# Two attentions in a two-layer transformer: two heads to an output slot, value products by chunk, four row groups

## The chip, the cores and the metric

One core of a Trainium2 chip runs the kernel. The metric is the time of one execution in microseconds. A core has TensorE (PE; its weight loads are shown as PEld), VectorE (DVE), ScalarE (ACT), GpSimd (POOL) and SyncE (SP). Each takes its own list of instructions strictly in order and waits on semaphores.

## The reference, cut to what matters

There are 32 sequences of 256 tokens with 128 features, and two layers. A layer is an attention with 16 heads of 8 features and then a mixture of experts with 2 of 8 experts for each token. Both are wrapped in a layer norm with a shift and a scale for each sequence.

```python
# layer 0
q = rms_norm(q); k = rms_norm(k)
scores = tanh(q @ k.T / sqrt(8) / 50) * 50
y = softmax(where(causal, scores, -inf)) @ v;   x = x + ga * (y @ w_o.T)
# layer 1
att = q @ k.T / sqrt(8)
y = softmax(where(causal, att, -inf)) @ v;      x = x + ga * (y @ w_proj)
# after each: h = layernorm(x) * (1 + cb) + sb, a router, two experts, x = x + gb * ...
```

In layer 0 the cap keeps the exponent small and no maximum is subtracted. In layer 1 a maximum of each row has to be found first.

## The kernel before, in words

Every engine runs the same sequence of steps, `steps(eng, step)`. In step b an engine calls `stage(n, work)`, which does `work` for sequence b+n, in the order in which the stages are written. This hand-written order of each engine, with the semaphores, is the whole schedule. So seven steps are in flight: `front` (normalized input) for b+3, projections for b+2, preparation of queries and keys for b+1, scores and softmax for b, output and residual for b-1, second norm for b-2, router for b-3.

The 16 heads' scores are cut into six chunks of 128x1024: three kinds for each half of the heads. Kinds 0 and 1 hold four heads each (first 128 keys against 256 queries), kind 2 the second 128 keys of all eight heads. PSUM banks 0 to 3 hold two chunks in turn. ScalarE takes tanh (line 690) and exp (692), in layer 1 exp alone (694). GpSimd zeroes what the causal mask forbids (482, `mask`). TensorE multiplies with the values when all three masks of a half are done (959, 961, `values`): a head's output takes a slot of 32 columns, so eight heads fill one PSUM bank, and ScalarE copies it out twice a step (699).

Layer 0 scores (`scores_by_rows`, 880 and 883) use float32 products on two groups of 32 rows. Mean squares of q and k come from VectorE (1247, 1249), and all roots of a step from one chain of small VectorE instructions (1177 to 1183, `step_roots`). These roots also serve the norm of b+3 (`front_norm`, 1204) and of b-2 (`back_norm`), which GpSimd scales and shifts (`front` 463, 464; `back` 496, 497). The router (998) waits for `copy_h2` (709) on ScalarE.

Layer 1 splits q and k into three bf16 pieces in slots of 64 columns (`split`, `fill_q`, `fill_k`), transposes them, forms maxima scores (921, with the mask added by 923) in two PSUM banks in turn, reduces them on VectorE (1308, 1310, twelve times), writes the negated maxima into the slot and transposes again (`transposed_qm`). GpSimd also gathers and adds the experts' outputs of layer 0 there (`gather_y`, `combine_y`).

## Time and profile before

| | us |
|---|---|
| median of 3 runs (lowest, highest) | 2413.88 (2409.6, 2420.38) |
| the profiled execution, its own time | 2415.43 |
| its span, first to last instruction | 2413.6 |
| PE / DVE / ACT / POOL busy in the span | 1846.2 / 1485.4 / 1287.3 / 1262.0 |

The page's second part cuts the span into 40 slices of 60 us. The first attention fills slices 2 to 10 and the second slices 18 to 31. The two expert stages are seen by their DMA traffic (117 to 209 GB/s), and between attention and experts lie the routing stages, in which VectorE is busiest and TensorE's granted clock is low. A busy time sums over stages, so it doesn't say by itself what a stage waits for.

### The profile page before, as it was taken

The page shows a single profiled execution, that of the slowest core. Times are in us where ns is not written, and L with a number is a line of the kernel's source. Part 1 is how long each engine was busy: PE and PEld are TensorE (multiplying, and loading weights), DVE is VectorE, ACT ScalarE, POOL GpSimd, SP SyncE. Part 2 cuts the span into 40 slices and gives each one's busy share as a digit, 9 for nine tenths or more (in the row PEclk, how much of TensorE's full clock was granted, in tenths as well). Part 3 has the DMA queues.
Part 4 walks back from the last instruction along what each step waited for, and adds up shares of the span by engine and source line. Part 5 has one row for each costly group of instructions (what it writes and reads, how often), then busy time and mean ns, then how long its engine had stood idle before and what let it go on. Part 6 is the DMA issues. An engine that isn't in the chain of part 4 may idle for free.

```text
span 2413.6 us, 53494 instructions
## 1 busy us (share of the span) xinstructions
PE 1846.2 (76%) x16508; PEld 1389.6 (58%) x16508; DVE 1485.4 (62%) x4429; ACT 1287.3 (53%) x2219; POOL 1262.0 (52%) x1622
## 2 busy tenths in 40 slices
PE   3888988886469999567777777877777259999980
PEld 1666666664158888445555555555555128888770
DVE  5666666666931212268888888888887863333326
ACT  2989888894432222146565566556565243333326
POOL 3555555554044444356656665665643026777770
PEclk7999999997579999779999999999999559999995
DMA  2110111110046666310111110110100035666657
GB/s 51 33 41 29 39 36 32 39 27 16 0 117 183 190 188 182 90 32 24 35 31 27 34 30 26 35 30 26 33 18 18 5 98 170 189 200 194 186 147 209
DMA packets 134092, 186.42 MB, mean 77 GB/s; under 512 B 22619, under 2 KB 106847, under 8 KB 134000
## 3 DMA queue, kind: packets, MB, share of 16 engines
q1 hardware_dynamic: 107568, 145.66, 19.6%
q0 software_dynamic: 17728, 35.43, 6.5%
q10 hardware_dynamic: 8704, 4.20, 0.6%
q8 instruction: 47, 0.77, 0.1%
q14 instruction: 45, 0.37, 0.1%
HBM read 154.73 MB, written 31.39 MB: 77 GB/s over the span
## 4 chain that ended last, share of the span: by engine, by line
PE 40%; DVE 21%; issue 13%; ACT 12%; DMA 10%; POOL 3%; ACTq 1%; DVEq 1%; SPq 0%; POOLq 0%
DMA probs_all<-exp 8%; PE ps L1097 7%; ACT tanh L690 5%; PE ps L1121 5%; PE ps L921 4%; PE ps L880 3%; PE ps L1107 3%; PE ps L853 3%; PE ps L894 2%; DVE mxr L1308 2%; PE ps L959 2%; PE ps L923 2%; PE ps L984 2%; ACT KT_all L679 1%; DVE permA L1479 1%
## 5 line engine op out<-in xcount | busy, mean ns | idle before, releaser
L482 POOL TENSOR_SCALAR_AFFINE_SELECT probs_all<-probs_all 128x512 f32<-128x512 f32 (+1 forms) x384 | 304.3, 792 | 470.4 <-ACT probs_all L694 273.7
L1097 PE MATMUL ps<-xT,probs_all 128*128 128x256 f32 x1136 | 281.2, 391 | 43.3 <-DMA probs_all<-exp 27.5
L694 ACT ACTIVATE probs_all<-ps 128x1024 f32<-128x1024 f32 x192 | 192.8, 1022 | 124.8 <-PE ps L939 124.0
L1097 PEld LDWEIGHTS ps<-xT,probs_all 128*128 128x128 f32 x1136 | 206.6, 192 | 82.9 <-issue 38.3
L1507 DVE COPY xT<-ps 128x256 f32<-128x256 f32 x142 | 60.3, 424 | 307.7 <-PE ps L1085 307.7
L921 PE MATMUL ps<-KT_all,QTa 128*128 128x128 bf16 (+1 forms) x1024 | 194.9, 263 | 67.1 <-DVE KT_all L1300 29.1
L690 ACT ACTIVATE tanh<-ps 128x1024 f32<-128x1024 f32 x192 | 195.3, 1017 | 39.6 <-PE ps L880 39.6
L1121 PE MATMUL ps<-probs_all,tanh 128*128 128x128 f32 x1704 | 214.0, 275 | 1.8 <-DVE yo L1523 1.2
L1121 PEld LDWEIGHTS ps<-probs_all,tanh 128*128 128x128 f32 x1704 | 207.6, 192 | 6.1 <-issue 1.5
L692 ACT ACTIVATE probs_all<-tanh 128x1024 f32<-128x1024 f32 x192 | 203.0, 1057 | 6.0
L779 ACT ACTIVATE tanh<-ps 128x1024 f32<-128x1024 f32 x71 | 72.7, 1024 | 241.0 <-PE ps L1121 222.7
L1308 DVE TENSOR_REDUCE mxr<-ps 128x2 f32<-128x512 f32 x256 | 165.1, 684 | 30.3 <-PE ps L923 29.8
L921 PEld LDWEIGHTS ps<-KT_all,QTa 128*128 128x128 bf16 x1024 | 100.3, 101 | 138.6 <-DVE mxr L1308 48.2
L923 PE MATMUL ps<-causal,identb 128*128 128x128 bf16 x1024 | 180.1, 229 | 0.0
L583 POOL DMA_INDIRECT xg<-h_dram,idx x142 | 136.5, 962 | 80.9 <-POOL idx L579 57.5
L611 POOL DMA_INDIRECT y_dram<-yo,sca_i x142 | 143.4, 1010 | 59.4 <-issue 37.0
L959 PE MATMUL ps<-probs_all,Vx 128*32 128x256 f32 x2048 | 166.2, 397 | 2.0 <-POOL probs_all L482 2.0
L512 POOL DMA_INDIRECT yin<-y_dram,yidx x128 | 129.8, 1014 | 56.9 <-issue 30.3
L787 ACT ACTIVATE tanh<-ps,probs_all 128x256 f32<-128x256 f32 x142 | 59.6, 471 | 174.7 <-PE ps L1097 174.7
L880 PE MATMUL ps<-QT,KT_all 32*128 32x256 f32 x1024 | 147.0, 405 | 1.6 <-DVE KT_all L1285 1.6
L1107 PE MATMUL ps<-oT,probs_all 128*128 128x256 f32 x568 | 135.8, 382 | 0.1
L602 POOL DMA_INDIRECT Qx<-h_dram,gat_i x72 | 70.2, 975 | 109.6 <-DVE gat_i L1500 88.0
(227 smaller groups left out, 4330.9 us busy)
## 6 DMA issues: line engine op xcount, KB each, us to landing
probs_all<-exp SPq DMA_DIRECT2D x71, 707.0 KB
probs_all<-exp SPq DMA_DIRECT2D x71, 512.0 KB
modB<-mod_dram SPq DMA_DIRECT2D x64, 192.0 KB, 3.1
y_dram<-yo SPq DMA_DIRECT2D x71, 128.0 KB, 4.0
modF<-mod_dram SPq DMA_DIRECT2D x64, 128.0 KB, 3.3
h_dram<-hB SPq DMA_DIRECT2D x64, 128.0 KB, 2.9
probs_all<-y_dram SPq DMA_DIRECT2D x32, 256.0 KB, 3.8
X<-x SPq DMA_DIRECT2D x32, 128.0 KB, 2.4
```

The source lines that it names most:

```text
L482: nc.gpsimd.affine_select(out=v, in_=v, compare_op=ALU.is_ge, fill=0.0, base=0, pattern=[[0, v.shape[1]], [1, P]], channel_multiplier=-1). ...
L690: nc.scalar.activation(tanh[c % 2][:, :], src, ACT.Tanh, scale=QK_SCALE / SOFTCAP).then_inc(q["tanh_done"], 1)
L692: nc.scalar.activation(dst, tanh[c % 2][:, :], ACT.Exp, scale=SOFTCAP).then_inc(q["exp_done"], 1)
L694: nc.scalar.activation(dst, src, ACT.Exp, scale=QK_SCALE).then_inc(q["exp_done"], 1)
L880: last = nc.tensor.matmul(ps[:, 2 * (c % 2) + i, v * S:(v + 1) * S], KTf[b.parity][rows, 2 * kind + v, 0:P], QTf[b.parity][rows, :], start ...
L921: nc.tensor.matmul(ps[:, bank, col:col + n], QTa[:, g * S + qt * P:g * S + qt * P + P], kv[:, (i * ng + g) * S:(i * ng + g) * S + n], star ...
L923: last = nc.tensor.matmul(ps[:, bank, col + n - P:col + n], identb[:, :], causal[:, :], start=False, stop=True)
L959: nc.tensor.matmul(o, v, pr[:, first:first + S], start=True, stop=False)
L1097: last = nc.tensor.matmul(o[:, f * ST:(f + 1) * ST], we[j.slot(4)][:, f * P:(f + 1) * P], xT[j.phase % 2][:, :], start=True, stop=True)
L1107: last = nc.tensor.matmul(ps[:, 6, g * ST:(g + 1) * ST], we[j.slot(4)][:, at:at + P], hz[j.phase % 2][:, f * ST:(f + 1) * ST], start=f == ...
L1121: last = nc.tensor.matmul(ps[:, bank, s_ * P:(s_ + 1) * P], hid[j.phase % 2][:, h0 + f * ST + s_ * P:h0 + f * ST + (s_ + 1) * P], we[j.slo ...
L1308: ins = V.reduce_max(mxr[:, 0, H + 2 * m:H + 2 * m + 2], bank.rearrange("p (h n) -> p h n", h=2), AX.X)
```

## The change

- Layer 0: `score_pair` computes one kind for both halves at once, on four row groups, into all four banks. ScalarE then does tanh, tanh, exp, exp.
- Both: `values(b, f, kind)` runs once for each chunk; two heads share a 32-column output slot, so all 16 heads fill one bank, which is copied, transposed and divided once a step. `copy_h2` and the router move to the end of the step.
- Layer 1: q and k go as float32 into slots of 16 columns (`copy_slots`), without pieces. `four_groups` issues scores of b on two row groups (banks 0, 1) and maxima scores of b+1 on the other two (banks 2, 3). There are six reductions over two banks each instead of twelve over one. Two copies of queries move from VectorE to ScalarE.
- VectorE's order is new in both layers: in layer 0 `mean_squares` runs for b+2 and stands ahead of the roots; in layer 1 `step_roots` is cut in two, and `front_norm` and `back_norm` stand between the reductions.
- Setup: the modulation's inputs are loaded first, the projection weights in one DMA, and GpSimd rearranges them with 17 copies. Two memsets of KT and, after layer 0, four memsets are gone.

Lines that were removed are left out below, except at the top; blank added lines too.

```diff
-SLOT = (32, 64)
+SLOT = 16
...
-        pieces = sb("pieces", [P, 3, 512], bf16)
-        Qx = sb("Qx", [P, 2 * H * 64], bf16)
-        Kx = sb("Kx", [P, 2 * H * 64], bf16)
+        QKx = sb("QKx", [P, 2 * 2 * 2 * H * SLOT])
+        QKs = QKx[:, :].rearrange("p (i t k h n) -> p i t k h n", i=2, t=2, k=2, h=H)
...
+        MAXIMA = ((1, 0), (1, 1), (0, 0), (0, 1), (0, 2), (1, 2))
...
+                def mask(b, f, kind):
+                    pool.wait_ge(q["exp_done"][f], b.index(3, kind + 1))
+                    v = probs[f][:, kind * 1024:(kind + 1) * 1024]
...
                 def step(b, stage):
                     if l == 0:
+                        stage(0, mask, 0, 0)
+                        stage(0, mask, 1, 0)
                         stage(1, values)
                         stage(3, front)
+                        stage(0, mask, 0, 1)
                         stage(-2, back)
+                        stage(0, mask, 1, 1)
                         stage(-1, residual)
+                        stage(0, mask, 0, 2)
+                        stage(0, mask, 1, 2)
                     else:
                         stage(4, gather_y)
+                        stage(0, mask, 0, 0)
                         stage(1, values)
+                        stage(0, mask, 0, 1)
                         stage(-2, back)
+                        stage(0, mask, 0, 2)
                         stage(3, front)
+                        stage(0, mask, 1, 0)
+                        stage(-1, residual)
+                        stage(0, mask, 1, 1)
                         stage(4, combine_y)
+                        stage(0, mask, 1, 2)
...
+                def capped(b, f, kind):
+                    act.wait_ge(q["score_psum"][f], b.index(3, kind + 1))
+                    wait(act, q["exp_done"][f], b.index(3, kind))
+                    nc.scalar.activation(tanh[f][:, :], ps[:, 2 * f:2 * f + 2, :].rearrange("p a b -> p (a b)"), ACT.Tanh,
+                                         scale=QK_SCALE / SOFTCAP).then_inc(q["tanh_done"][f], 1)
+                def exponential(b, f, kind):
+                    wait(act, q["pv_psum"][f], b.index(3, kind - 2))
+                    dst = probs[f][:, kind * 1024:(kind + 1) * 1024]
                     if l == 0:
...
+                def copy_o(b):
+                    for f in range(2):
+                        act.wait_ge(q["pv_psum"][f], b.index(3, 3))
+                    wait(act, q["ot_psum"], b.index(1, 0))
+                    nc.scalar.activation(oT[0][:, 0:2 * S], ps[:, 6, :], ACT.Copy).then_inc(q["o_ready"], 1)
...
                     if l == 0:
+                        stage(0, capped, 0, 0)
+                        stage(0, capped, 1, 0)
+                        stage(-1, copy_o)
+                        stage(0, exponential, 0, 0)
+                        stage(0, exponential, 1, 0)
                         stage(2, copy_h)
+                        stage(0, capped, 0, 1)
+                        stage(0, capped, 1, 1)
+                        stage(0, exponential, 0, 1)
+                        stage(-1, copy_y)
+                        stage(0, exponential, 1, 1)
                         stage(2, copy_qkv)
+                        stage(0, capped, 0, 2)
+                        stage(0, capped, 1, 2)
+                        stage(0, exponential, 0, 2)
+                        stage(0, exponential, 1, 2)
+                        stage(-3, copy_h2)
+                    else:
+                        stage(0, exponential, 0, 0)
+                        stage(1, copy_qa)
+                        stage(-1, copy_o)
+                        stage(0, exponential, 0, 1)
+                        stage(2, copy_h)
+                        stage(0, exponential, 0, 2)
                         stage(-1, copy_y)
+                        stage(2, copy_slots)
+                        stage(0, exponential, 1, 0)
+                        stage(0, exponential, 1, 1)
+                        stage(0, exponential, 1, 2)
+                        stage(-3, copy_h2)
                         stage(1, copy_qm)
...
+                def score_pair(b, kind):
+                    if kind == 0:
+                        pe.wait_ge(q["qk_ready"], b.index(2, 2))
+                    for f in range(2):
+                        wait(pe, q["tanh_done"][f], b.index(3, kind))
+                    n = 2 if kind < 2 else 4
+                    for v in range(n):
+                        for f in range(2):
+                            for i in range(2):
+                                rows = slice(64 * f + 32 * i, 64 * f + 32 * i + 32)
+                                if kind < 2:
+                                    last = nc.tensor.matmul(ps[:, 2 * f + i, v * S:(v + 1) * S], KTf[b.parity][rows, 2 * kind + v, 0:P],
+                                                            QTf[b.parity][rows, :], start=True, stop=True)
+                                else:
+                                    last = nc.tensor.matmul(ps[:, 2 * f + i, v * P:(v + 1) * P], KTf[b.parity][rows, v, P:S],
+                                                            QTf[b.parity][rows, P:S], start=True, stop=True)
+                            if v == n - 1:
+                                last.then_inc(q["score_psum"][f], 1)
...
+                def four_groups(b, c, m):
+                    x = b.plus(1)
+                    scored, maximal = c is not None and b.exists(), m is not None and x.exists()
+                    if scored:
+                        half, kind = c // 3, c % 3
+                        wait(pe, q["exp_done"][(c + 5) % 6 // 3], b.index(3, kind) if kind > 0 or half == 0 else b.index(3, 3))
+                        if c == 0:
+                            pe.wait_ge(q["qk_ready"], b.index(1, 1))
+                    if maximal:
+                        if m == 0:
+                            pe.wait_ge(q["qa_ready"], x.index(1, 1))
+                            pe.wait_ge(q["k_ready"], x.index(1, 1))
+                        wait(pe, q["max_done"], x.index(6, m))
+                        half_x, kind_x = MAXIMA[m]
+                        n = 2 if kind_x < 2 else 4
+                    for v in range(4):
                         for i in range(2):
+                            if scored and kind < 2 and v < 2:
+                                rows = slice(64 * half + 32 * i, 64 * half + 32 * i + 32)
+                                last = nc.tensor.matmul(ps[:, i, v * S:(v + 1) * S], KTf[b.parity][rows, 2 * kind + v, 0:P],
+                                                        QTm[b.parity][rows, kind * S:(kind + 1) * S], start=True, stop=True)
+                            if scored and kind == 2:
+                                rows = slice(64 * half + 32 * i, 64 * half + 32 * i + 32)
+                                last = nc.tensor.matmul(ps[:, i, v * P:(v + 1) * P], KTf[b.parity][rows, v, P:S],
+                                                        QTm[b.parity][rows, (v // 2) * S + P:(v // 2 + 1) * S], start=True, stop=True)
+                        if scored and i == 1 and v == (1 if kind < 2 else 3):
+                            last.then_inc(q["score_psum"][half], 1)
+                        for i in range(2):
+                            if maximal and kind_x < 2 and v < 2:
+                                rows = slice(64 * half_x + 32 * i, 64 * half_x + 32 * i + 32)
+                                nc.tensor.matmul(ps[:, 2 + i, v * S:(v + 1) * S], QTx[rows, kind_x * S + P:(kind_x + 1) * S],
+                                                 KTf[x.parity][rows, 2 * kind_x + v, :], start=v == 0, stop=False)
+                            if maximal and kind_x == 2:
+                                rows = slice(64 * half_x + 32 * i, 64 * half_x + 32 * i + 32)
+                                nc.tensor.matmul(ps[:, 2 + i, v * P:(v + 1) * P], QTx[rows, (v // 2) * S:(v // 2) * S + P],
+                                                 KTf[x.parity][rows, v, 0:P], start=v == 0, stop=False)
+                    if maximal:
+                        for i in range(2):
+                            diagonal = ps[:, 2 + i, :].rearrange("p (v n) -> p v n", v=n)
+                            last = nc.tensor.matmul(diagonal[:, :, diagonal.shape[2] - P:], identb[:, :],
+                                                    causal[:, :].unsqueeze(1).to_broadcast([P, n, P]), start=False, stop=True)
+                        last.then_inc(q["max_psum"], 1)
...
+                def values(b, f, kind):
+                    pe.wait_ge(q["masked"][f], b.index(3, kind + 1))
+                    if f == 0 and kind == 0:
                         pe.wait_ge(q["v_ready"], b.index(1, 1))
+                        wait(pe, q["o_ready"], b.index(1, 0))
+                    for e in range(2):
+                        for r4 in range(4):
+                            h = 8 * f + 2 * r4 + e
+                            v = Vx[b.parity][:, :, :, :].rearrange("p t h n -> p t (h n)")[:, :, 32 * h - 16 * e:32 * h - 16 * e + 32]
+                            first, second = place(f, e, r4)
+                            o = ps[32 * r4:32 * r4 + 32, 6, f * S:(f + 1) * S]
+                            if kind == e:
+                                last = nc.tensor.matmul(o, v[:, 0, :], probs[f][:, first:first + S], start=f == 0 and kind == 0, stop=False)
+                            if kind == 2:
+                                last = nc.tensor.matmul(o[:, P:S], v[:, 1, :], probs[f][:, second:second + P], start=False,
+                                                        stop=f == 1 and e == 1)
+                    last.then_inc(q["pv_psum"][f], 1)
...
+                        stage(0, score_pair, 0)
+                        stage(-1, values, 0, 2)
+                        stage(-1, values, 1, 2)
+                        stage(1, transposed_qk)
+                        stage(2, transposed_h)
+                        stage(0, score_pair, 1)
+                        stage(-1, transposed_o)
+                        stage(0, values, 0, 0)
+                        stage(0, values, 1, 0)
+                        stage(2, qkv_products, 0)
+                        stage(-1, transposed_y)
+                        stage(2, qkv_products, 1)
+                        stage(0, score_pair, 2)
+                        stage(-1, projection)
+                        stage(0, values, 0, 1)
+                        stage(0, values, 1, 1)
+                        stage(-3, transposed_h2)
                         stage(-3, router_logits)
+                    else:
+                        four_groups(b, 0, None)
+                        stage(1, transposed_q)
+                        stage(-1, values, 1, 2)
+                        four_groups(b, 1, 0)
                         stage(2, transposed_h)
+                        stage(-1, transposed_o)
+                        four_groups(b, 2, 1)
+                        stage(0, values, 0, 0)
+                        stage(2, qkv_products, 0)
                         stage(-1, transposed_y)
+                        stage(2, qkv_products, 1)
+                        four_groups(b, 3, 2)
+                        stage(0, values, 0, 1)
                         stage(-1, projection)
+                        four_groups(b, 4, 3)
+                        stage(0, values, 0, 2)
+                        four_groups(b, 5, 4)
+                        stage(0, values, 1, 0)
+                        stage(-3, transposed_h2)
+                        four_groups(b, None, 5)
+                        stage(2, transposed_k)
+                        stage(0, values, 1, 1)
+                        stage(-3, router_logits)
                         stage(1, transposed_qm)
...
+                    V.tensor_tensor(KTf[b.parity].rearrange("p (g v) n -> p g v n", g=2),
+                                    ps[:, 5, :].rearrange("p (g n) -> p g n", g=2).unsqueeze(2).to_broadcast([P, 2, 2, S]),
+                                    own_rows[:, 4:6].unsqueeze(1).unsqueeze(3).to_broadcast([P, 2, 2, S]), ALU.mult).then_inc(q["k_ready"], 1)
...
+                        dve.wait_ge(q["max_psum"], b.index(6, m + 1))
+                        half, kind = MAXIMA[m]
+                        if kind < 2:
+                            ins = V.reduce_max(QKs[:, b.parity, 1, 0, 8 * kind + 4 * half:8 * kind + 4 * half + 4, HD],
+                                               ps[:, 2:4, :].rearrange("p r (v n) -> p (r v) n", v=2), AX.X, negate=True)
                         else:
+                            at = QKs[:, b.parity, 0, 0, :, HD].rearrange("p (g f r v) -> p f r g v", g=2, f=2, r=2)[:, half]
...
+                def back_values(b):
+                    dve.wait_ge(q["ot_psum"], b.index(1, 1))
+                    o = ps[:, 7, :].rearrange("p (h n) -> p h n", n=16)
+                    V.reciprocal(rec[:, :], o[:, :, HD]).then_inc(q["rec_ready"], 1)
+                    wait(dve, q["yT_psum"], b.index(1, 0))
+                    dve.wait_ge(q["rec_ready"], b.index(1, 1))
+                    V.tensor_tensor(y[:, :, :].rearrange("p t (h d) -> p (t h) d", d=HD), o[:, :, 0:HD],
+                                    rec[:, :].unsqueeze(2).to_broadcast([P, 2 * H, HD]), ALU.mult).then_inc(q["y_ready"], 1)
...
                 def step(b, stage):
                     if l == 0:
                         stage(1, front_slots)
                         stage(1, front_copies)
+                        stage(-1, back_values)
+                        stage(2, mean_squares)
                         stage(-1, back_residual)
+                        step_roots(b, 0)
+                        step_roots(b, 1)
                         stage(3, front_norm)
                         stage(-2, back_norm)
+                        stage(-3, back_logits)
+                    else:
+                        step_roots(b, 0)
+                        stage(1, maxima, 0, 1)
+                        stage(-1, back_values)
+                        stage(1, maxima, 1, 2)
+                        step_roots(b, 1)
+                        stage(1, maxima, 2, 3)
+                        stage(3, front_norm)
                         stage(-1, back_residual)
+                        stage(1, maxima, 3, 4)
+                        stage(-2, back_norm)
+                        stage(1, maxima, 4, 5)
+                        stage(1, maxima, 5, 6)
+                        stage(2, copy_k)
+                        stage(-3, back_logits)
+                        stage(1, clear_maxima)
...
```

## Rows read from the trace of the kernel before

**Rows 1.** Busy time by stage: stretch, us, each engine's busy (instructions), granted clock, DMA.

```profile
90.00:540.00 450.00, 403.49 (x4308) 275.19 (x4308) 300.03 (x998) 401.62 (x519) 253.03 (x327) 0.98 0.13 35
...
580.00:700.00 120.00, 48.93 (x183) 26.97 (x183) 91.95 (x370) 45.35 (x135) 21.16 (x28) 0.53 0.08 25
...
1120.00:1840.00 720.00, 564.29 (x6518) 409.44 (x6516) 612.76 (x1606) 428.45 (x750) 429.06 (x585) 0.94 0.11 29
```

**Rows 2.** Lines 1284 and 1300, once a step: count, duration ns, first and last start.

```profile
L1284 DVE COPY QT<-ps x32: 423/425/425, 48.4 to 552.8; 128x256 f32<-128x256 f32 x32
...
L1300 DVE COPY KT_all<-ps x32: 1203/1207/1217, 1039.3 to 1838.7; 64x1024 int32<-64x1024 int32 x32
```

**Rows 3.** Waits, 90 to 540 us: who waited for whom, total us, times, longest.

```profile
ACT tanh L690 <- PE ps L880: 28.7, 55, 0.7
```

**Rows 4.** Timeline, ScalarE, one stretch of the first attention: start us, us, instruction.

```profile
299.75 1.02 ACT L690 ACTIVATE tanh<-ps 128x1024 f32<-128x1024 f32 x1
300.80 1.06 ACT L692 ACTIVATE probs_all<-tanh 128x1024 f32<-128x1024 f32 x1
301.76 0.58 ACT L699 ACTIVATE oT<-ps 128x512 f32<-128x512 f32 x1
...
304.25 0.85 ACT L642 ACTIVATE qkv<-ps 128x384 f32<-128x384 f32 x2
```

**Rows 5.** Timeline, VectorE, same attention, part of one step.

```profile
310.98 0.42 DVE L1354 TENSOR_TENSOR attn<-ps,modB 128x256 f32<-128x256 f32 x1 [1.48 <-PE ps L984]
...
312.04 0.69 DVE L1249 TENSOR_REDUCE ms<-qk 128x64 f32<-128x512 f32 x1
313.01 0.49 DVE L1223 BATCH_NORM_STATS2 stF<-X 128x6 f32 x2 [0.28 <-DVE ms L1249]
...
317.69 0.23 DVE L1183 SCALAR_TENSOR_TENSOR roots<-roots 128x68 f32<-128x68 f32 x1
...
319.15 0.60 DVE L1204 TENSOR_SCALAR hF<-X,mvF,roots 128x128 f32 x2
```

**Rows 6.** Timeline, GpSimd, same attention.

```profile
303.04 0.73 POOL L463 TENSOR_TENSOR hF<-hF,modF 128x256 f32<-128x256 f32 x1
...
304.98 1.10 POOL L482 TENSOR_SCALAR_AFFINE_SELECT probs_all<-probs_all 128x1024 f32<-128x1024 f32 x1
306.04 0.73 POOL L496 TENSOR_TENSOR hB<-hB,modB 128x256 f32<-128x256 f32 x1
...
307.91 0.64 POOL L482 TENSOR_SCALAR_AFFINE_SELECT probs_all<-probs_all 128x512 f32<-128x512 f32 x1 [0.33 <-ACT probs_all L692]
```

**Rows 7.** Timeline, TensorE, same attention, clock 1.00.

```profile
310.70 0.64 PE L959 MATMUL ps<-probs_all,Vx 128*32 128x256 f32 x8
...
312.14 0.44 PE L992 MATMUL ps<-identf,hB 128*128 128x128 f32 x2
312.51 1.13 PE L880 MATMUL ps<-QT,KT_all 32*128 32x256 f32 x8
313.58 0.61 PE L998 MATMUL ps<-router_sb,h2T 128*128 128x8 f32 x4
```

**Rows 8.** Timeline, TensorE, after long idle times, at the lower clock.

```profile
50.05 2.08 PE L880 MATMUL ps<-QT,KT_all 32*128 32x256 f32 x8 [1.65 <-DVE KT_all L1285]
...
584.80 1.02 PE L998 MATMUL ps<-router_sb,h2T 128*128 128x8 f32 x4 [0.47 <-ACT h2T L709]
```

**Rows 9.** Groups by line and shape: busy us, mean ns, idle before.

```profile
L1308 DVE TENSOR_REDUCE mxr<-ps 128x2 f32<-128x512 f32 x256 | 165.1, 684 | 30.3 <-PE ps L923 29.8
...
L1285 DVE TENSOR_TENSOR KT_all<-ps,own_rows 128x1024 f32<-128x1024 f32 x32 | 38.8, 1214 | 0.0
```

**Rows 10.** Timeline, VectorE, second attention: the first and last of 13 root instructions.

```profile
1523.80 0.17 DVE L1177 TENSOR_SCALAR roots<-mvF 128x2 f32<-128x2 f32 x1
...
1526.06 0.16 DVE L1183 SCALAR_TENSOR_TENSOR roots<-roots 128x4 f32<-128x4 f32 x1
```

**Rows 11.** Timeline, ScalarE, start of the kernel.

```profile
12.50 0.26 ACT L627 ACTIVATE tanh<-tanh 128x64 f32<-128x64 f32 x1 [10.41 <-DMA tanh<-c_t]
```

532 lines of the change are left out of this document (141 added, 391 removed).

## Prediction

> **What bounds the kernel now.** I read first the busy time by stage, then the start times of an instruction that occurs once a step, then the waits of each attention, then one step of each engine in order of time. The stages [rows 1] show for the first attention ACT 401.6 of 450 us and PE 403.5: ScalarE is nearly full. In the second VectorE has 612.8 of 720 us, PE 564.3. A step takes (552.8 - 48.4)/31 = 16.27 us in the first and (1838.7 - 1039.3)/31 = 25.79 us in the second [rows 2]. ScalarE's only wait of size in the first is for scores, 28.7 us in 28 steps, 1.0 a step [rows 3]. Its instructions start 1.05 and 0.96 us apart for a tanh and an exp [rows 4], so twelve fill 12.1 us of 16.3. The expert and routing stages are not touched, so the sum is made for the two attentions.
>
> **First attention, by engine sums.** One 0.58 us copy of the outputs goes (0.5 of pitch), one pair of small VectorE instructions, four of eight transposes of o. Score products fill four row groups: four products on two groups take 1.13 us [rows 7]; eight on four groups I take at 1.2 until the first half is complete, bounds 1.1 and 2.2. None of this decides, since what has changed is who is queued behind whom.
>
> **The loop in the new order.** I follow the in-order lists of the diff, starting from the first tanh of step b.
> (1) ScalarE does four tanh, four exp, the output copy, two small copies and only then `copy_qkv` for b+2: 8 x 1.0 + 0.5 + 2 x 0.3 + 0.85 = 9.9 us [rows 4], with the small copies at half the wide one.
> (2) VectorE's `mean_squares` for b+2 waits for it, and behind it stand the residual, the roots and `front_norm` for b+3. Residual and mean squares took 310.98 to 312.73, 1.75 us; statistics and roots 313.01 to 317.92, 4.9; the norm 0.60 [rows 5]. With 0.25 of handing over: 7.5 us.
> (3) GpSimd's `front` for b+3 waits for this norm, and ahead of the masks of kind 1 of step b, which are queued behind it: `front` 303.04 to 304.98, 1.9; mask 0.64; `back` 2 x 0.73 and a gap, 1.6; mask 0.64 [rows 6]. 4.8 us. Before, the norms came early in VectorE's step, and GpSimd found them ready.
> (4) TensorE's `values(1, 1)` waits for the last mask: a half took 310.70 to 312.14, 1.44 for three kinds, so 0.5. Then the transposes of h2 0.44, on ScalarE `copy_h2` 0.4, the router 0.61, and only behind it `score_pair` for b+1, 1.2 [rows 7]. With three handovers of 0.1: 3.45 us to the next first tanh.
> The loop is 9.9 + 7.5 + 4.8 + 3.45 = 25.65 us against 16.27. Nothing can run ahead: all four waits name the same step, and each stands ahead of the next in a list.
>
> What of it is hidden? During (2) and (3) ScalarE has its two tanh and two exp of kind 2 (4 us) and then nothing, and TensorE is idle from the second projection product and the third score pair until the kind 1 masks, some 9 us. TensorE's clock after such idling: in the routing stage, 48.9 of 120 us busy, the granted clock was 0.53 [rows 1], the 1.2 GHz level, and the four score products after a wait took 2.08 instead of 1.13 us [rows 8, 7]; the router took 1.02 instead of 0.61. I take (4) at this level: 0.95 + 0.7 + 0.4 + 1.02 + 2.2 + 0.3 = 5.6 us. Loop 27.8 us. (1) has slack for the slower second pair, which needs 2.2 us and has the copy and both exps, 2.5 us, beside it. The Trainium skill ("TensorE: Matmul & The Clock Gate", "Why this matters for your kernels") advises against idle gaps between bursts of products, as the clock then falls to half; the trace agrees, with 0.53 in the routing stage.
>
> I count 30 steps with the whole loop (the first and last lack stages). Added: 30 x (27.8 - 16.3) = 345 us. At the full clock 30 x (25.65 - 16.3) = 281.
>
> **Second attention.** Removed from VectorE: the pieces, six of twelve reductions' starts, one copy. The reduction of 512 elements takes 0.684 us and a 1024-element PSUM read 1.21 [rows 9]; six double reductions cost between 6 x 1.15 and 6 x 1.37; I take 1.22 each. But the maxima scores have one buffer now. TensorE fills banks 2 and 3 (four products in the time of one pair of groups, 1.1, then two for the mask, 0.35: 1.45; 1.7 for kind 2), VectorE reduces, and neither overlaps the other. Step, from the first score block, in us: block 1.1, exp 1.0, copy of queries 0.6, handover: second block at 2.8. Block and reduction 1.45 + 1.22 + 0.15: third block at 5.6, its reduction done at 8.4. `step_roots` part 1 now stands here, 1523.80 to 1526.22, 2.4 us [rows 10], so the third reduction starts at 10.85, and the fifth block at 12.2. The fourth reduction ends at 14.9.
> Here is the same trap, smaller: `back_norm` (0.7) stands behind this reduction, GpSimd's `back` (1.6) waits for it, the kind 2 mask of the first half (1.1) is behind `back` [rows 6], and TensorE's `values(0, 2)` (0.5) waits for that mask ahead of block six. So block six starts at 14.9 + 0.7 + 1.7 + 1.1 + 0.6 = 19.0, not at 15.0. Then block 1.75, reduction, block 1.7, reduction (to 25.2), transposes 0.75, ScalarE's copy 0.75: the next step at 26.7 us. With TensorE idle from 13.7 to 18.5, the blocks behind it run partly at 1.2 GHz; full price 3 us and more, taken 2.5. Loop 29.2 against 25.79: 30 x 3.4 = 102 us. Bounds 26.2 and 31.5: 12 to 170 us.
>
> ScalarE loses the twelve piece copies, the 64x2048 copy and one of 128x1024, which weren't the bound; GpSimd has nothing less, and its gathers still fit. Adding 17 copies at setup costs nothing: its first `front` waits for the modulation and the first norm anyway. Loading the modulation first lets ScalarE start before 12.50 us [rows 11], by up to 7; I take 6 us off.
>
> A rule that speaks against the second change: the Trainium skill ("TensorEngine Tiling (Array Packing)", "Key Properties") says that a change of tiling mode drains TensorE, and seven blocks now switch from 32 rows to the full array and back. In the trace a score block on row groups started at 312.51, and the full-array transposes ahead of it ended at 312.14 + 0.44 = 312.58 [rows 7]: no more than 0.1 us is to be seen. By the row the blocks stay as above; as a cost it is a rival below.
>
> **Sum.** Profiled execution 2415.4 + 345 + 102 - 6 = 2856; the median of the runs lies 1.5 lower: 2855 us. I expect no stage but the attentions to change by over 5 us.
>
> **Rivals.**
> A. The same two loops, but TensorE's clock is back at 2.4 GHz by the time each counts, as it was for most of both attentions (0.98 and 0.94 in rows 1). 2415.4 + 281 + 30 x 0.9 - 6 = 2718, less 1.5: 2716 us. For it: idle stretches of 1 to 2 us in the attentions cost little so far. Against it: the new stretch is of 9 us.
> B. Faster: engine sums decide, since GpSimd's `front` finds the norm of b+3 there. It decides if VectorE has that norm before GpSimd has done its first two masks. Then the first attention is ScalarE's 12.1 + 0.5 + 0.9 + 0.85 = 14.4 us and the wait for router and first pair behind the last exp, 2.0: 16.4, no change; the second falls to its alternation without the late mask, 26.7 - 4.0 = 22.7, at the present clock 23.3: 30 x 2.5 = 75 us saved. 2415.4 - 75 - 6 - 1.5 = 2333 us. For it: it is how the step of before works. Against it: the list has `copy_qkv` and the roots between.
> C. Each block pays for switches of mode and for weight loads that don't overlap in four groups: 0.2 us twice a block, 7 blocks and 3 pairs a step. 30 x (2.8 + 1.2) = 120 on top of the forecast, 2975 us. Against it: the 0.1 us above. For it: 32 weight loads in one block are more than any row shows.
> D. The change doesn't do what it says: scores on four groups don't run side by side, pair 2.2 at full clock. That alone adds 1 us a step to the first loop and to each block of the second, 30 x (2 + 6 x 0.9) = 220: 3075 us.
>
> **How the numbers follow.** Forecast 0.60, A 0.20, B 0.06, C 0.10, D 0.04. The range reaches from below A to C: 2690 to 2975. Half a per cent, 12 us, is about what a measurement can tell here from no change. Only B is faster, and between B and A lies a small mixture near zero: faster 0.06, same 0.01, slower 0.93.
>
> **What would show it.** In the profile after, start times once a step should lie 26 to 28 us apart in the first attention and 27 to 30 in the second. ScalarE's busy share of the first falls from 89% to about 55%. The waits should name in the first attention: GpSimd's `front` waiting for the norm, VectorE's mean squares for the qkv copy, ScalarE's first tanh of a step for the scores, each for several us a step; in the second GpSimd's `back` for the norm and TensorE's values for a mask. The granted clock should be well under 0.98 in the first. The forecast is wrong if `front` shows no wait, if the first attention keeps 16 to 17 us a step, or if the time is under 2650 us; rival A if the clock stays near 1 and the loop near 25.6; C and D if blocks on four groups take over 2 us at the full clock.

## Result: 2838 us, 17% slower, by the two loops of the prediction

| | before | after |
|---|---|---|
| median of the runs, us | 2414.17 (2409.6 to 2420.38, 4 runs) | 2838.24 (2821.45 to 2841.87, 4 runs) |
| ratio | | 1.1741, 95% interval 1.1687 to 1.1794 |
| profiled execution: own time, span, us | 2415.4, 2413.6 | 2837.75, 2835.9 |
| mean granted clock | 0.897 | 0.793 |

The forecast was 2855 us, with 2690 to 2975 as its range. First the busy time by stage after the change (columns as in [rows 1]):

```profile
90.00:800.00 710.00, 405.08 (x4146) 241.48 (x4146) 301.55 (x948) 365.30 (x484) 228.87 (x325) 0.70 0.08 22
1400.00:2240.00 840.00, 649.57 (x6812) 402.72 (x6808) 394.75 (x1040) 275.89 (x397) 434.20 (x606) 0.85 0.09 26
```

In the first attention ScalarE, 89% busy in [rows 1], is now at 365.30 of 710, 51%; TensorE is at 57% and its clock fell from 0.98 to 0.70. In the second VectorE fell from 85% to 47%. No engine is full: both attentions wait. The instruction that occurs once a step (this is what answers to [rows 2]; the first and last start give the pace):

```profile
L1261 DVE COPY QT<-ps x32: 423/424/425, 42.1 to 834.8; 128x256 f32<-128x256 f32 x32
...
L1269 DVE TENSOR_TENSOR KT_all<-ps,own_rows x32: 1212/1214/1225, 1327.4 to 2234.7; 128x1024 f32<-128x1024 f32 x32
```

(834.8 - 42.1)/31 = 25.57 us a step in the first against 16.27, and 29.27 in the second against 25.79. A step in the middle of the first, without the short steps at either end, takes 26.29 (below). From the first to the last tanh 295.2 us were added, from the first to the last exp of the second attention 117.1, between the two 10.7, behind the last 3.4; the first tanh starts 4.1 us earlier. Together 422.3 us, the difference of the spans.

The waits of the first attention (90 to 800 us; who waited for whom, total us, times, longest):

```profile
PEld ps L953 <- POOL probs_all L483: 327.0, 84, 10.1
POOL hF L463 <- DVE hF L1197: 314.5, 28, 11.5
...
ACT h2T L693 <- PE ps L990: 240.8, 25, 9.9
...
DVE qk L1242 <- ACT qkv L645: 106.5, 27, 4.6
ACT tanh L663 <- PE ps L860: 99.8, 27, 11.2
```

GpSimd stands 314.5/28 = 11.2 us a step ahead of `front`, waiting for the norm; TensorE's value products wait for the masks queued behind `front`; ScalarE waits for the transposes of h2 behind those products (240.8/25 = 9.6 us a step) and then for the score pair (99.8/27 = 3.7); VectorE's mean squares wait for the copy of qkv (106.5/27 = 3.9). [rows 3] had 28.7 us as ScalarE's largest wait. And of the second (1400 to 2240 us):

```profile
POOL hB L497 <- DVE hB L1197: 266.6, 28, 9.9
DVE QKx L1283 <- PE ps L929: 252.7, 58, 6.9
...
PEld ps L955 <- POOL probs_all L483: 133.3, 28, 4.8
```

Here `back` waits 9.5 us a step for the norm, `values(0, 2)` 4.8 us for the mask behind it, and the last two reductions for the blocks behind those values. The whole loop of the first attention, from one `front` to the next, in order of time (start us, us, engine, instruction, in brackets the idle time before and what ended it):

```profile
402.63 0.72 POOL L463 TENSOR_TENSOR hF<-hF,modF 128x256 f32<-128x256 f32 x1 [11.52 <-DVE hF L1197]
...
404.10 0.64 POOL L483 TENSOR_SCALAR_AFFINE_SELECT probs_all<-probs_all 128x512 f32<-128x512 f32 x1
404.70 0.73 POOL L497 TENSOR_TENSOR hB<-hB,modB 128x256 f32<-128x256 f32 x1
404.79 1.08 PE L953 MATMUL ps<-probs_all,Vx 128*32 128x256 f32 x8 [9.87 <-POOL probs_all L483]
...
406.19 0.64 POOL L483 TENSOR_SCALAR_AFFINE_SELECT probs_all<-probs_all 128x512 f32<-128x512 f32 x1
406.88 1.08 PE L953 MATMUL ps<-probs_all,Vx 128*32 128x256 f32 x8 [1.00 <-POOL probs_all L483]
...
407.89 0.69 PE L990 MATMUL ps<-identf,hB 128*128 128x128 f32 x2
408.62 0.38 ACT L693 ACTIVATE h2T<-ps 128x256 f32<-128x256 f32 x1 [9.91 <-PE ps L990]
409.06 1.02 PE L996 MATMUL ps<-router_sb,h2T 128*128 128x8 f32 x4 [0.47 <-ACT h2T L693]
410.00 2.09 PE L860 MATMUL ps<-QT,KT_all 32*128 32x256 f32 x16
412.13 1.94 ACT L663 ACTIVATE tanh<-ps 128x1024 f32<-128x1024 f32 x2 [3.13 <-PE ps L860]
...
420.90 0.88 ACT L645 ACTIVATE qkv<-ps 128x384 f32<-128x384 f32 x2
421.81 0.69 DVE L1242 TENSOR_TENSOR qk<-qkv 128x512 f32<-128x512 f32 x1 [3.42 <-ACT qkv L645]
...
428.23 0.60 DVE L1197 TENSOR_SCALAR hF<-X,mvF,roots 128x128 f32 x2
428.92 0.72 POOL L463 TENSOR_TENSOR hF<-hF,modF 128x256 f32<-128x256 f32 x1 [11.21 <-DVE hF L1197]
```

This is the chain of the prediction: `front`, mask, `back`, mask (GpSimd, 402.63 to 406.83); values, transposes, router, score pair (to 412.13); ScalarE's list up to the copy of qkv (to 421.78); mean squares, roots, norm (to 428.83). Score pair (x16: two records for each of its eight products) and router ran at the 1.2 GHz level, 2.09 and 1.02 us, behind the 9.87 us of waiting at 404.79.

### The profile page after: what moved, and what is told of

Read it like the earlier page. It is cut to its first block, busy times and chain, and to the rows that moved or that the text cites. A ratio compares the mean times of both kernels' runs of the same rounds, so it can differ in the third digit from the quotient of the medians.

```text
span 2835.9 us, 51501 instructions
## 1 busy us (share of the span) xinstructions
PE 1940.5 (68%) x16506; PEld 1341.4 (47%) x16508; DVE 1226.7 (43%) x3695; ACT 1066.9 (38%) x1771; POOL 1219.0 (43%) x1630
## 4 chain that ended last, share of the span: by engine, by line
PE 41%; issue 19%; DVE 15%; POOL 9%; DMA 7%; ACT 6%; ACTq 1%; POOLq 1%; DVEq 0%; SPq 0%
PE ps L1091 6%; DMA probs_all<-exp 6%; PE ps L1115 4%; PE ps L909 4%; PE ps L955 3%; PE ps L953 3%; PE ps L1101 3%; POOL probs_all L483 3%; PE ps L913 3%; PE ps L929 3%; PE ps L860 2%; DVE QKx L1279 2%; PE ps L873 2%; PE ps L996 2%; PE ps L924 2%
## 5 line engine op out<-in xcount | busy, mean ns | idle before, releaser
L953 PE MATMUL ps<-probs_all,Vx 128*32 128x256 f32 x2048 | 198.4, 472 | 332.9 <-POOL probs_all L483 332.2
L953 PEld LDWEIGHTS ps<-probs_all,Vx 128*32 128x32 f32 x2048 | 45.6, 119 | 423.8 <-POOL probs_all L483 392.1
L1279 DVE TENSOR_REDUCE QKx<-ps 128x4 f32<-128x1024 f32 x128 | 156.9, 1226 | 178.2 <-PE ps L929 175.2
L463 POOL TENSOR_TENSOR hF<-hF,modF 128x256 f32<-128x256 f32 x64 | 48.5, 758 | 378.7 <-DVE hF L1197 378.6
L955 PE MATMUL ps<-probs_all,Vx 128*32 128x128 f32 x2048 | 118.2, 388 | 131.6 <-POOL probs_all L483 131.6
L1283 DVE TENSOR_REDUCE QKx<-ps 128x8 f32<-128x1024 f32 x64 | 78.5, 1226 | 271.3 <-PE ps L929 271.3
L909 PE MATMUL ps<-QT,KT_all 32*128 32x256 f32 x1024 | 164.8, 443 | 44.2 <-ACT QT L657 24.8
L596 POOL DMA_INDIRECT QKx<-h_dram,gat_i x142 | 138.4, 975 | 131.0 <-DVE gat_i L1450 88.0
L497 POOL TENSOR_TENSOR hB<-hB,modB 128x256 f32<-128x256 f32 x64 | 46.9, 733 | 333.2 <-DVE hB L1197 333.2
L920 PE MATMUL ps<-KT_all,QTa 32*128 32x256 f32 x1024 | 157.9, 429 | 10.5 <-DVE QKx L1279 7.6
```

The lines of the kernel that those rows point to most:

```text
L909: last = nc.tensor.matmul(ps[:, i, v * S:(v + 1) * S], KTf[b.parity][rows, 2 * kind + v, 0:P], QTm[b.parity][rows, kind * S:(kind + 1) * S ...
L920: nc.tensor.matmul(ps[:, 2 + i, v * S:(v + 1) * S], QTx[rows, kind_x * S + P:(kind_x + 1) * S], KTf[x.parity][rows, 2 * kind_x + v, :], st ...
L953: last = nc.tensor.matmul(o, v[:, 0, :], probs[f][:, first:first + S], start=f == 0 and kind == 0, stop=False)
L955: last = nc.tensor.matmul(o[:, P:S], v[:, 1, :], probs[f][:, second:second + P], start=False, stop=f == 1 and e == 1)
L1279: ins = V.reduce_max(QKs[:, b.parity, 1, 0, 8 * kind + 4 * half:8 * kind + 4 * half + 4, HD], ps[:, 2:4, :].rearrange("p r (v n) -> p (r v ...
```

## Experiments

Only the order of instructions is changed in all but one kernel. The orders are those of the step functions. Where nothing else is said, a time is that of one execution beside runs of the kernel before of 2415 to 2419 us (medians).

**e1: GpSimd's order in the first attention.** `front` and `back` go behind all masks of the step.

```
 stage(1, values)
-stage(3, front)
 stage(0, mask, 0, 1)
-stage(-2, back)
 stage(0, mask, 1, 1)
 stage(-1, residual)
 stage(0, mask, 0, 2)
 stage(0, mask, 1, 2)
+stage(3, front)
+stage(-2, back)
```

> The changed kernel with one edit: in the first attention GpSimd does front and back last in its step, behind all six masks. Theory (the loop through copy_qkv, roots, norm, front, masks, values, router, first score pair): the masks no longer wait for the norms, so the first attention falls from 25.6 to between 16.5 and 18 us a step (ScalarE's own 14.4 and the wait for router and first pair make 16.4; a shorter loop copy_qkv, mean squares, roots, slots, transposes, second score pair is 16.8), and the time from 2838 to about 2560 us (2530 to 2600). GpSimd's front waits no longer stand in TensorE's way; the clock of the first attention rises from 0.70 to over 0.9. Rival (the order is harmless, and the four row groups, the value products by chunk or the two banks for each tanh cost the time): within 30 us of 2838.

2651.33 us, 187 less than the changed kernel. The step is (662.4 - 41.5)/31 = 20.03 us rather than 25.57. So the place of these two in GpSimd's queue costs 5.5 us a step, and the loop of the prediction is real; but I had expected 16.5 to 18, and something else holds the step at 20. The clock came back to 0.75 (90 to 600 us), not to over 0.9. `front` and `back` moved together, so their shares aren't told apart.

**e2: GpSimd's order in the second attention.** `back` goes behind the mask (1, 1).

```
 stage(0, mask, 0, 1)
-stage(-2, back)
 stage(0, mask, 0, 2)
 ...
 stage(0, mask, 1, 1)
+stage(-2, back)
 stage(4, combine_y)
```

> The changed kernel with one edit: in the second attention GpSimd does back behind the mask of kind 1 of the second half instead of ahead of the kind 2 mask of the first half. Theory: the wait of values(0, 2) for that mask (4.5 us a step) goes, and TensorE's idle time with it; the step falls from 29.3 to 23.5 to 25 us, the time from 2838 to about 2685 us (2660 to 2720). Rival (mode switches or weight loads in the blocks on four row groups set the step): the wait moves elsewhere and the time stays above 2790.

2666.77 us, 171 less. The step falls to (2068.8 - 1328.6)/31 = 23.88 us, 5.4 less and below the 25.79 of the kernel before: without the late mask, the new second attention is the faster one, by 1.9 us a step.

**e3: both orders**, timed against the kernel before.

> Both edits of GpSimd's order together, all else as changed. Theory: both savings add, 2838 - 278 - 153 = 2405 us (2370 to 2450), so the rebuilt attentions are worth nothing or little over the kernel before, which is at 2414, once the two order faults are gone. Rival (the rebuilt products themselves are slow): over 2600. Rival (the rebuilt products carry a large gain that only the order hid): under 2330.

Median 2481.97 us, ratio 1.0267 (1.0226 to 1.0308); 20.05 and 23.82 us a step. The two add up (187 + 171 = 358 us, measured 356), but the first is worth less than the 278 us expected, and 2482 is over the 2450 that the theory allowed. So 356 of the 424 us of loss are the places of `front` and `back`. The other 68 us are mostly a balance: the first attention still takes 119 us more than before (637.6 instead of 518.9, first to last tanh), and the second now takes 57 less (747.2 instead of 804.1, first to last exp). VectorE in one of the first attention's steps:

```profile
406.66 0.69 DVE L1242 TENSOR_TENSOR qk<-qkv 128x512 f32<-128x512 f32 x1 [3.30 <-ACT qkv L645]
...
410.67 1.09 DVE L1171 TENSOR_SCALAR roots<-ms 128x64 f32<-128x64 f32 x1
...
414.74 0.60 DVE L1197 TENSOR_SCALAR hF<-X,mvF,roots 128x128 f32 x2
415.54 1.58 DVE L1197 TENSOR_SCALAR hB<-X,mvB,roots 128x128 f32 x2 [0.21 <-DVE hF L1197]
417.37 0.17 DVE L1311 COPY LG<-ps 128x16 f32 x1 [0.24 <-DVE hB L1197]
417.46 1.02 DVE L1250 TENSOR_TENSOR qk<-qkv,roots 128x512 f32<-128x512 f32 x1
```

Mean squares, roots, both norms, the logits, and only then the slots (L1250) that TensorE transposes ahead of score pair 1. That transpose waited 4.42 us, at 418.53. It closes a second loop: copy of qkv, mean squares, roots, norms, slots, transposes, score pair 1, tanh, exp, copy of qkv.

**e4: TensorE's clock.** 12 products of 128x384 into bank 5 in the first attention, whose results nobody reads, behind the projection.

```
+def keep_busy(b):
+    pe.wait_ge(q["qkv_ready"], b.index(2, 2))
+    for _ in range(12):
+        nc.tensor.matmul(ps[:, 5, 0:3 * D], hT[:, 0, :], wqkv_sb[:, l, :], start=True, stop=True)
 ...
 stage(-1, projection)
+stage(2, keep_busy)
```

> The changed kernel with twelve more products of the projection's size (128x384, 0.64 us each at the full clock) on TensorE in each step of the first attention, into a bank that is free then, between the projection and the value products of kind 1, where TensorE is idle for 9 us; results unused. Nothing else is changed. Theory: the loop stays, but the clock of the first attention goes from 0.70 to over 0.9, and value products, transposes, router and first score pair behind the idle time take 3.5 instead of 5.3 us: 1.5 to 1.8 us a step, 45 to 55 us in all, 2785 to 2800 us. Rival (the clock has no part in the loop): 2838 or more.

2802.55 us, 36 less and short of the 2800 expected; the mean clock rises from 0.793 to 0.851 (in the first attention from 0.70 to 0.89), the step falls from 25.57 to (814.9 - 42.0)/31 = 24.93. Only some 20 of the 36 us belong to the edit: from the start to the last tanh 862.2 becomes 842.7. The second attention, which it doesn't touch, took 18 us less in this one execution (902.8 instead of 921.2, first to last exp). More work on TensorE made the first attention faster, but of 9.3 us that the step grew, only 0.6 comes back so. That isn't all that the clock costs there: in the step at 403 to 431 us the value products behind the masks take 0.64 instead of 1.08 us, transposes of h2 0.44 instead of 0.69 and the router 0.61 instead of 1.02, but the score pair that closes the loop still takes 2.08.

**e5: the second loop.** On top of e3: the slots right behind the roots, the score pair 1 ahead of the transposes of h.

```
 VectorE                          TensorE
-stage(1, front_slots)            stage(1, transposed_qk)
 stage(1, front_copies)          -stage(2, transposed_h)
 ...                              stage(0, score_pair, 1)
 step_roots(b, 1)                +stage(2, transposed_h)
+stage(2, front_slots)
 stage(3, front_norm)             ScalarE: copy_h behind both capped(., 1)
```

> On top of e3_both_orders, in the first attention only: VectorE writes the normalized slots (L1250) of batch +2 right behind the roots, ahead of both normalizations, instead of batch +1's at the start of the next step; TensorE does score pair 1 ahead of the transposes of h, and ScalarE copies h behind the two tanh of pair 1. Theory (a second loop sets e3's step: copy of qkv, mean squares, roots, norms, slots, their transposes, score pair 1, tanh, copy of qkv; 20.0 us): the norms and the logits (414.74 to 417.46 in e3) leave the loop, so the transposes start 2.6 us earlier, and the step is 17.4 us (17 to 18); total 2482 - 31 x 2.6 = 2401, 2385 to 2420. Rival (the mask and ScalarE chain still sets the step, and the wait of the transposes only stands beside it): under 0.5 us a step, 2470 to 2482.

2400.63 us where 2401 was expected, and the step is (583.2 - 41.8)/31 = 17.46, expected 17.4. The second loop is shown; that the total fits to a microsecond is luck, as single executions of a kernel differ by more (2821 to 2842 for the changed one). In this one execution the kernel is 15 us below the one before.

**e6: transposes of the slots behind score pair 1.**

```
-stage(1, transposed_qk)
 stage(0, score_pair, 1)
+stage(1, transposed_qk)
 stage(2, transposed_h)
```

> As e5_slots_early, and TensorE transposes the slots behind score pair 1 instead of ahead of it, so that no score product waits for the slots of the next batch. Theory: the loop over the roots then closes only through the second half of the qkv product and its copy, about 8.1 (mean squares to roots) + 1.0 (slots) + 1.1 (transposes) + 1.7 (copies) + 1.5 (product, copy) = 13.5 us, and ScalarE's own work (14.4 us busy a step) with its gaps sets 16 to 17 us; total 2482 - 31 x 3.5 = 2373, 2350 to 2400. Rival (ScalarE's order already sets e5): same as e5.

2404.18 us: the rival. The step is 17.75; the wait for the slots no longer sets it, and my 16 to 17 us for ScalarE left out its wait for the first tanh, 3.13 us in a step of its timeline.

**e7: roots of the second attention ahead of the first reduction**, on top of e6.

```
 step_roots(b, 0)
+step_roots(b, 1)
 stage(1, maxima, 0, 1)
 stage(-1, back_values)
 stage(1, maxima, 1, 2)
-step_roots(b, 1)
```

> As e6_transposes_behind_pair, and in the second attention the eleven short root instructions run ahead of the first reduction, where VectorE waited 3.4 us, instead of between the second and the third. Theory: the third reduction waited 0.7 us on them in e3 and the prediction took 2.4, so the step of 23.8 us falls by 0.7 to 2.4: 20 to 75 us less than e6, near 2345 (2300 to 2380), below the kernel before (2414). Rival (the products between the reductions set that stretch): within 8 us of e6.

Median 2384.69 us, ratio 0.9886 (0.9858 to 0.9914), 5 us outside the expected range. The second attention's step falls from 23.83 to 23.17: the 0.7 that a wait showed in e3, not the 2.4 that the root instructions last. The price in the prediction (2.4) was the duration; most of it lay beside TensorE's block.

**e8: the edit of e5 alone on the changed kernel.**

> The changed kernel with the edit of e5_slots_early alone, GpSimd's orders as they are. Theory (in the changed kernel the loop over GpSimd's queue sets the step, 25.6 us, and the loop over the slots has room): the slots come 2.6 us earlier but nothing late waits for them, while both normalizations come 1.0 us later and they are in the loop: 31 x 1.0 = 31 us slower, 2838 to 2875. Rival (the slots are in the loop here too): 2.6 us a step faster, 2755.

2845.86 us. From the first to the last tanh it takes 838.7 us instead of 814.1, 24.6 more, near the 31 expected: where `front` sets the step, earlier slots gain nothing and later norms cost. The second attention, which the edit doesn't touch, took 15.4 us less in this one execution (891.9 instead of 907.3 from first to last L1269), which hides it in the total, as in e4; the reason wasn't looked for.

**e9: first score pair ahead of the router**, on top of e7.

```
-stage(0, score_pair, 0)
 stage(-1, values, 0, 2)
 ...
 stage(0, values, 1, 1)
+stage(1, score_pair, 0)
 stage(-3, transposed_h2)
 stage(-3, router_logits)
```

> On top of e7_roots_ahead, in the first attention: TensorE does score pair 0 of the next batch right behind the value products of chunk 1, ahead of the transposes of h2 and the router's product, which came first in e7 (nothing else is changed). Theory (in e5 to e7 ScalarE's first tanh waits 3.1 us a step because attn, the transposes of h2, their copy and the router's product stand in TensorE's order ahead of the score pair): that wait falls to under 1.2 us, the step from 17.7 us to 15.5 to 16.5, total 2385 - 30 x 1.7 = 2334, 2305 to 2360. Rival (the loop over the roots sets the step also now): within 10 us of e7. Second rival (copy_h2 now waits behind the score pair and holds ScalarE as long): the same, with the wait shown at h2T.

Median 2415.81 us, ratio 1.0006 (0.9986 to 1.0025): 31 us slower than e7, which neither theory had; the step is (625.6 - 41.6)/31 = 18.84. The wait that I aimed at is gone, yet the step is longer. One of its steps:

```profile
412.65 0.72 POOL L463 TENSOR_TENSOR hF<-hF,modF 128x256 f32<-128x256 f32 x1 [3.75 <-DVE hF L1197]
...
414.34 0.73 POOL L497 TENSOR_TENSOR hB<-hB,modB 128x256 f32<-128x256 f32 x1 [0.16 <-DVE hB L1197]
...
415.82 1.22 POOL L483 TENSOR_SCALAR_AFFINE_SELECT probs_all<-probs_all 128x512 f32<-128x512 f32 x2
...
416.69 1.93 PE L953 MATMUL ps<-probs_all,Vx 128*32 128x256 f32 x16 [1.38 <-POOL probs_all L483]
```

Now the masks of kind 0 stand behind `front` and `back`, the value products behind the masks, and they run at the lower clock (1.93 for 16, against 1.07 at 402.36 in e3), ahead of the qkv product that the next mean squares wait for. That is no single step: from 90 to 540 us the transposes of y behind them take 0.63 us or more in 18 of 24 steps, against 2 of 25 in e7.

**e10: the same edit alone on the changed kernel.**

> The changed kernel with the edit of e9_pair_before_router alone, GpSimd's orders as they are. Theory (step 4 of the predicted loop: values (1,1), transposes of h2, copy of h2, router's product, score pair 0 stand in series): the transposes, the copy and the router's product, 1.7 to 2.5 us, leave the loop, and the total falls by 30 x 2 = 60 us to 2778 (2760 to 2795). Rival (the loop closes elsewhere): within 8 us of 2838.

2819.09 us, 19 less, between theory and rival; 14 of it lie in the first attention (800.3 instead of 814.1 us, first to last tanh). ScalarE's line says why:

```profile
428.11 2.09 PE L860 MATMUL ps<-QT,KT_all 32*128 32x256 f32 x16
430.13 0.69 PE L990 MATMUL ps<-identf,hB 128*128 128x128 f32 x2
430.86 0.38 ACT L693 ACTIVATE h2T<-ps 128x256 f32<-128x256 f32 x1 [11.42 <-PE ps L990]
```

`copy_h2` is ScalarE's last instruction ahead of the first tanh, so transposes and copy stay in the loop behind the score pair, and only the router's product (1.02 us) leaves it. I had read TensorE's list and not ScalarE's.

**e11 and e12: out of the third loop.** `back` behind the masks of kind 0 of the next step, the first half of the qkv product ahead of the values of kind 0; e11 on top of e9, e12 on top of e7.

```
 GpSimd                           TensorE
 stage(0, mask, 0, 0)            +stage(2, qkv_products, 0)
 stage(0, mask, 1, 0)             stage(0, values, 0, 0)
+stage(-3, back)                  stage(0, values, 1, 0)
 stage(1, values)                -stage(2, qkv_products, 0)
 ...
 stage(3, front)
-stage(-2, back)
```

> On top of e9_pair_before_router, in the first attention: GpSimd does the back pair (h2) behind both masks of chunk 0 of the next step instead of ahead of them, and TensorE does the first half of the qkv product ahead of the value products of chunk 0. Theory (e9 removed ScalarE's wait but a third loop, mean squares 403.23, roots, norms, front and back pair, masks 0, value products 0, qkv product, copy of qkv, mean squares, took 18.8 us): back pair and value products leave that loop, and it shrinks to 8.7 (mean squares to norm) + 2.2 (front) + 1.1 (transposes and copy of h) + 3.2 (values beside the masks, second product, copy) = 15.2 us; ScalarE with its remaining gaps sets 15.2 to 16.5; total 2416 - 31 x 3 = 2323, 2300 to 2360. Rival (the transposes and the low clock of TensorE set it): over 2390.

> As e11_product_ahead, but with score pair 0 behind the router's product as in e7_roots_ahead. Theory: here ScalarE's wait of 2.6 to 3.1 us for the first score pair stands, and only its wait at the copy of y (1.9 us a step in e6) goes: step 16.2 us rather than 17.7, total 2385 - 31 x 1.5 = 2339, 2320 to 2365, some 15 us over e11. Rival (e9's edit only hurts, whatever the loop): e12 faster than e11.

e11: 2382.88 us, ratio 0.9850 (0.9803 to 0.9897), step 17.62. e12: 2365.07 us, ratio 0.9781 (0.9730 to 0.9832), step 16.95. The edit gains 33 us on e9 and 20 on e7, so the third loop was there, but both miss their numbers, and e12 is the faster: the rival that e9's edit only hurts holds. A reason that the traces offer is where the low clock falls. In e11:

```profile
410.68 0.69 PE L828 MATMUL ps<-identf,hF 128*128 128x128 f32 x2 [1.64 <-POOL hF L464]
...
413.50 1.94 PE L953 MATMUL ps<-probs_all,Vx 128*32 128x256 f32 x16
415.37 0.69 PE L973 MATMUL ps<-identf,y 128*128 128x128 f32 x2
```

In e12 the same three instructions, the last one a step later:

```profile
400.87 1.07 PE L953 MATMUL ps<-probs_all,Vx 128*32 128x256 f32 x16
401.87 0.44 PE L973 MATMUL ps<-identf,y 128*128 128x128 f32 x2
...
415.40 0.43 PE L828 MATMUL ps<-identf,hF 128*128 128x128 f32 x2 [0.42 <-POOL hF L464]
```

With the score pair early, TensorE runs out of work ahead of the transposes of h (1.64 us of waiting) and does the run up to the qkv copy at the 1.2 GHz level; with the router first it idles less there (0.42). Not every step is like these two: of those from 90 to 540 us, the transposes of h take 0.67 us or more in 20 of 25 in e11 and in 9 of 26 in e12 (so too at 398.48, a step before the one shown), the transposes of y 0.69 in 6 of 25 and in none of 27. In e12 the low clock meets the score pairs instead, over 1.6 us in 24 of 52, in e11 in none of 50. The mean clocks of 90 to 540 us hardly differ, and e12's is the lower one (0.86, against 0.88). No run held the clock and changed the order alone, so this is argued from two traces and not shown. e12 is the fastest kernel here, 2.2% under the one before.

## Why the prediction held, by its steps

- **The mechanism of the first attention** held in all four parts. Measured from 402.63: (3) 4.2 us (predicted 4.8), (4) 5.3 (5.6), (1) 9.65 (9.9), (2) 7.05 (7.5); with the handovers 26.29 rather than 27.8. Each term was 3 to 14% too large. In (3) and (2) most of it is in the rows that the sum was read from, where an instruction was longer than the same one elsewhere:

```profile
303.85 1.18 POOL L464 TENSOR_TENSOR hF<-hF,modF 128x256 f32<-128x256 f32 x1
...
316.32 0.54 DVE L1182 SCALAR_TENSOR_TENSOR roots<-roots 128x68 f32<-128x68 f32 x1
```

The first takes 0.72 us (403.43) and the second 0.23 (426.12) in the changed kernel's loop; that is 0.46 of the 0.6 in (3) and 0.31 of the 0.45 in (2). All waits that were to show the loop are there, and e1 shows that the queue's order is the cause. More than half of ScalarE's idle time stands one instruction earlier than predicted, at the copy of h2.
- **The term of the first attention was mis-sized:** 295 us measured against 345. 1.5 us a step are the terms above; besides, short steps at both ends bring the mean to 25.57.
- **Second attention:** 29.27 us a step against 29.2, 117 us against 102; the ends cost some 9 that I didn't count (31 x 3.48 = 108). The parts agree: `back` waits for the norm, then mask and `values(0, 2)`. But the price of the late mask was taken too low and the rest too high: 5.4 us a step go with it in e2, where rival B had 4.0; and the roots between the reductions cost 0.7 (e7 against e6), not 2.4.
- **"No stage but the attentions changes by over 5 us" failed:** from the last tanh to the first exp it is 10.7 us more, 500.1 instead of 489.4. It is 496.8 in e3 and 495.6 in e12, so some 4 us may go with the length of a step; the rest wasn't traced.
- **Setup:** 4.1 us off against 6.
- **Rival A** (clock back at 2.4 GHz) fell: 0.70 in the first attention, and the score pair of the loop at 2.09 us. The clock was rightly a small part, 345 - 281 = 64 us of the forecast. e4 gets some 20 us back with the closing score pair still at the low level, so the whole of its part isn't measured.
- **Rival B** (engine sums decide, faster) fell for this order, but it describes what the work can do: its second attention of 22.7 to 23.3 us a step was 23.88 without the late mask (e2) and was reached when the roots had moved too (e7, 23.17), its first of 16.4 nearly by e12 (16.95). Its point of decision was put well, but it named one wait, and there were three loops behind one another.
- **Rivals C and D** fell: 16 records of the score pair (eight products) take 1.15 us at the full clock in e12, where [rows 7] had 1.13 for half as many on two groups. Four groups run side by side.

```profile
409.21 1.15 PE L860 MATMUL ps<-QT,KT_all 32*128 32x256 f32 x16
```

In the second attention of the changed kernel a block of scores, maxima and mask takes 1.47 us (1797.37 to 1798.84) and its reduction 1.23, where the forecast had 1.45 and 1.22.

The Trainium skill ("TensorEngine Tiling (Array Packing)", "Key Properties") has each change of tiling mode drain TensorE. In the trace after, the router's full-array product ends at 409.06 + 1.02 = 410.08 and the row-group pair has started at 410.00; a cost of over 0.1 us isn't to be seen there, as far as modelled ends of products can tell.

## What to carry to other kernels

An engine's list is a wait for everything behind it. When stages are reordered, follow each waiting instruction's queue (here `front` ahead of two masks) round to itself: the time of that circle is the step, whatever the busy sums say. Take out one loop, and the next, a little shorter, sets the step (25.6, 20.0, 17.5, 17.0 us here); so find the next one in the trace before the gain is priced, and read the lists of all engines on it, ScalarE's too (e10). An idle wait that is removed from one engine may only put the idle time, and TensorE's low clock, in a worse place (e9).

## What the runs showed of the hardware

- **VectorE and GpSimd hold each other up.** Two 128x128 normalizations take 0.60 us, and 1.58 beside the two instructions of GpSimd's `front` (0.73 and 0.72, e3, from 415.51; the pair in the second attention of the changed kernel, with GpSimd waiting, takes 0.60). One root instruction over 64 elements takes 1.09 us (e3, 410.67) instead of 0.18 (the changed kernel, 425.18) and ends with the second of two masks of 1.07 each, 411.76 against 411.71. The slots take 1.02 instead of 0.69 beside `back`, whose second instruction, begun meanwhile, takes 1.05 (e3, 418.01) instead of 0.72. In e3 all of it lay in the second loop; in the first loop `front` waits for the first norm alone, 0.60. The Trainium skill ("SBUF — State Buffer", "Who interferes with whom") says that GpSimd shares a pair of ports with VectorE's instructions that have two inputs in SBUF or run in a two-port mode, and that whoever comes first blocks the other for the whole of its instruction. The root instruction agrees, as it ends with the mask; the norms' added 0.98 us, with 1.45 us of `front` beside them, doesn't settle it.
- **Useless work on TensorE can pay,** some 20 us for 12 products a step (e4, one execution), where the chain runs through products at the 1.2 GHz level.
- **An untouched stage differed by 15 to 18 us between single executions** (the second attention in e8 and e4; four executions of the changed kernel itself span 2821 to 2842 us), so that an effect of that size is to be read by stage and not from one total.
